# A router's gate with its matrix as TensorE's weights and the turned input moving

## The diff under test

In both routings the operands of the gate's matmul change sides. Before, a tile's 128x125 piece of `xT` was the weight side and the gate's 8 columns moved, so that the logits came out as 125 rows by 8. Now the gate's 128x8 half is the weight side and a group's turned columns move, up to 500 at a time, so that the logits come out as 8 rows by 500 in a PSUM tile of their own (bank 6 in the second routing). ScalarE copies them to `by_gate` in SBUF (`take_gate`), and TensorE turns them back tile by tile, 8x125 to 125x8, into the place that VectorE reads (`turn_back`). On TensorE `turn_back(q - 1)` follows the gate of group q; on ScalarE `take_gate(q - 1)` follows the two copies of group q. The diff of the first routing, in full, and of the second, cut to the part on TensorE:

```diff
--- before.py
+++ after.py
@@ -1482,8 +1482,9 @@
         top, total, place, kept = (sb(f"{k}_r", [P, T], F32) for k in ("top", "total", "place", "kept"))
         where = sb("where_r", [P, T], F32)
         psum = [ps(f"p_r{k}") for k in range(4)]
-        p_gate, p_count, p_total = ps("p_gate"), ps("p_count"), ps("p_total")
-        w_in = sem("w_in_r")
+        p_gate, p_count, p_total, p_by_gate = ps("p_gate"), ps("p_count"), ps("p_total"), ps("p_by_gate")
+        by_gate = sb("by_gate_r", [NE, N], F32)
+        w_in, gate_done, gate_read = sem("w_in_r"), sem("gate_done_r"), sem("gate_read_r")
         rows_done, var_ready, root_done = sem("rows_done_r"), sem("var_ready_r"), sem("root_done_r")
         dve_step = sem("dve_step_r")
         turned, turn_read, gated = sem("turned_r"), sem("turn_read_r"), sem("gated_r")
@@ -1525,12 +1526,21 @@
             @block.scalar
             def _(act):
                 root(nc, act, small[:, 1, :], small[:, 3, :], var_ready, root_done)
+
+                def take_gate(q):
+                    t0, k = QUADS[q]
+                    act.wait_ge(gate_done, q + 1)
+                    nc.scalar.copy(by_gate[:, t0 * P:(t0 + k) * P], p_by_gate[0:NE, 0:k * P]).then_inc(gate_read, 1)
+
                 n = 0
-                for t0, k in QUADS:
+                for q, (t0, k) in enumerate(QUADS):
                     for f in range(F):
                         act.wait_ge(turned, n + 1)
                         nc.scalar.copy(xT[:, f, t0 * P:(t0 + k) * P], psum[n % 4][:, 0:k * P]).then_inc(turn_read, 1)
                         n += 1
+                    if q >= 1:
+                        take_gate(q - 1)
+                take_gate(len(QUADS) - 1)
                 act.wait_ge(exp_asked, 1)
                 nc.scalar.activation(b[:], a[:], ACT.Exp).then_inc(exp_done, 1)
 
@@ -1538,16 +1548,28 @@
             def _(pe):
                 pe.wait_ge(w_in, 32)
 
+                def turn_back(q):
+                    pe.wait_ge(gate_read, q + 1)
+                    t0, k = QUADS[q]
+                    for t in range(t0, t0 + k):
+                        mm = nc.tensor.transpose(p_gate[0:P, t * NE:(t + 1) * NE], by_gate[:, t * P:(t + 1) * P],
+                                                 g.ident[0:NE, 0:NE])
+                    mm.then_inc(gated, 1)
+
                 def gate_quad(q):
                     pe.wait_ge(turn_read, F * (q + 1))
                     t0, k = QUADS[q]
-                    for t in range(t0, t0 + k):
-                        for f in range(F):
-                            mm = nc.tensor.matmul(p_gate[0:P, t * NE:(t + 1) * NE], xT[:, f, t * P:(t + 1) * P],
-                                                  gate[:, f, :], start=(f == 0), stop=(f == F - 1))
-                    mm.then_inc(gated, 1)
+                    if q >= 1:
+                        pe.wait_ge(gate_read, q)
+                    for f in range(F):
+                        mm = nc.tensor.matmul(p_by_gate[0:NE, 0:k * P], gate[:, f, :], xT[:, f, t0 * P:(t0 + k) * P],
+                                              start=(f == 0), stop=(f == F - 1))
+                    mm.then_inc(gate_done, 1)
+                    if q >= 1:
+                        turn_back(q - 1)
 
                 turn_tiles(nc, pe, xn, D, psum, g.ident, turn_read, turned, rows_done, T, gate_quad)
+                turn_back(len(QUADS) - 1)
                 pe.wait_ge(hot_ready, 1)
                 pe.wait_ge(consts, 6)
                 flat = hot[:].rearrange("p t e -> p (t e)")
...
                 pe.wait_ge(small_in, 80)
 
+                def turn_back(q):
+                    pe.wait_ge(gate_read, q + 1)
+                    t0, k = QUADS[q]
+                    for t in range(t0, t0 + k):
+                        mm = nc.tensor.transpose(bank[5][0:P, t * NE:(t + 1) * NE], by_gate[:, t * P:(t + 1) * P],
+                                                 g.ident[0:NE, 0:NE])
+                    mm.then_inc(gated, 1)
+
                 def gate_quad(q):
                     pe.wait_ge(turn_read, F * (q + 1))
                     t0, k = QUADS[q]
-                    for t in range(t0, t0 + k):
-                        for f in range(F):
-                            mm = nc.tensor.matmul(bank[5][0:P, t * NE:(t + 1) * NE], xT[:, f, t * P:(t + 1) * P],
-                                                  wr[:, f, :], start=(f == 0), stop=(f == F - 1))
-                    mm.then_inc(gated, 1)
+                    if q >= 1:
+                        pe.wait_ge(gate_read, q)
+                    for f in range(F):
+                        mm = nc.tensor.matmul(bank[6][0:NE, 0:k * P], wr[:, f, :], xT[:, f, t0 * P:(t0 + k) * P],
+                                              start=(f == 0), stop=(f == F - 1))
+                    mm.then_inc(gate_done, 1)
+                    if q >= 1:
+                        turn_back(q - 1)
 
                 turn_tiles(nc, pe, xn, D, bank[0:4], g.ident, turn_read, turned, rows_done, T, gate_quad)
+                turn_back(len(QUADS) - 1)
                 pe.wait_ge(picked, 1)
                 pe.wait_ge(consts, 6)
                 flat = both[:].rearrange("p t e -> p (t e)")
```

More of the change, by code:

```diff
@@ L2188, in route_second @@
         bank = [ps(f"bank_z{k}") for k in range(8)]
-        small_in = sem("small_in_z")
+        by_gate = sb("by_gate_z", [NE, N], F32)
+        small_in, gate_done, gate_read = sem("small_in_z"), sem("gate_done_z"), sem("gate_read_z")
         rows_done, var_ready, root_done = sem("rows_done_z"), sem("var_ready_z"), sem("root_done_z")
@@ L2231, in _, with take_gate @@
                 root(nc, act, small[:, 1, :], small[:, 3, :], var_ready, root_done)
+                def take_gate(q):
+                    t0, k = QUADS[q]
+                    act.wait_ge(gate_done, q + 1)
+                    nc.scalar.copy(by_gate[:, t0 * P:(t0 + k) * P], bank[6][0:NE, 0:k * P]).then_inc(gate_read, 1)
                 n = 0
-                for t0, k in QUADS:
+                for q, (t0, k) in enumerate(QUADS):
                     for f in range(F):
```

## The program it belongs to

```python
# first expert layer: x is the normalized input (3125, 256), gate_w is (256, 8)
logits = x @ gate_w + gate_b
probs = softmax(logits)
idx = argmax(probs)                       # one expert per node, with a capacity
pos = (cumsum(one_hot, axis=0) * one_hot).sum(-1) - 1
...
# second expert layer: Wr is (256, 8)
mu, var = mean(x), mean((x - mu) ** 2)
xn = (x - mu) * rsqrt(var + EPS) * gamma + beta
logits = einsum('bsd,de->bse', xn, Wr) + br
top_vals, top_idx = top_k(logits, 2)
w = softmax(top_vals)
...
```

## Baseline

| what | before |
|---|---|
| time, median of 3 (lowest to highest) | 2149.2 us (2143.49 to 2157.46) |
| the profiled execution's own time, its span | 2151.36 us, 2149.6 us |
| mean granted TensorE clock over the span | 0.882 |
| TensorE matmul busy, instructions | 1743.0 us (81%), 10492 |
| VectorE busy, ScalarE busy | 957.3 us (45%), 487.6 us (23%) |
| first routing: first transpose, logits read from PSUM | 789.05 us, 820.1 us |
| first routing: VectorE's wait for the gate (line 1546) before it reads the logits | 24.2 us |
| first routing: last tile normalized (line 609) begins | 795.5 us |
| second routing: first transpose, logits read from PSUM | 1767.9 us, 1800.8 us |
| second routing: last tile normalized (line 618) begins | 1783.5 us |

### One profiled run, no edit

The page is one execution under the profiler, slowest core; times in us unless marked ns, Lnnn a source line. Parts: engine busy times, 40 slices in busy tenths (PEclk is TensorE's granted clock), DMA queues, the critical chain, the costliest instruction groups (busy, mean ns, idle before and its releaser), DMA issues. The chain is left out here.

```text
span 2149.6 us, 31188 instructions
## 1 busy us (share of the span) xinstructions
PE 1743.0 (81%) x10492; PEld 1241.8 (58%) x10492; DVE 957.3 (45%) x2175; ACT 487.6 (23%) x1118; POOL 352.7 (16%) x441
## 2 busy tenths in 40 slices
PE   3459999949887674999939999999999715799991
PEld 3458999949887463666624445555444315566660
DVE  8988999956663253444461001110100256233334
ACT  2118888821110210222202000000000101222220
POOL 0103333300000002233110000000000000455550
PEclk7569999969999775999969999999999855899996
DMA  3104444420002540233167543444655061122216
GB/s 86 46 17 131 138 137 139 138 49 1 2 20 84 89 158 20 87 110 111 29 151 189 150 123 101 110 116 126 181 149 149 19 190 50 39 58 58 58 52 179
DMA packets 125024, 206.39 MB, mean 96 GB/s; under 512 B 34382, under 2 KB 102507, under 8 KB 124536
## 3 DMA queue, kind: packets, MB, share of 16 engines
q1 hardware_dynamic: 94608, 175.50, 30.0%
q0 software_dynamic: 25056, 23.92, 4.2%
q10 hardware_dynamic: 5250, 5.54, 0.9%
HBM read 140.65 MB, written 66.59 MB: 96 GB/s over the span
## 5 line engine op out<-in xcount | busy, mean ns | idle before, releaser
L2008 PE MATMUL bank_w<-strips_w,room_w 125*128 125x500 f32 (+1 forms) x700 | 269.2, 546 | 18.5 <-POOL strips_w L1893 16.6
L2008 PE MATMUL bank_w<-strips_w,later_w 125*128 125x500 f32 (+1 forms) x700 | 264.1, 538 | 3.2 <-DVE aggT_w L2071 1.6
L2008 PEld LDWEIGHTS bank_w<-strips_w,room_w 125*128 125x128 f32 x700 | 128.4, 193 | 161.5 <-issue 161.0
L2008 PEld LDWEIGHTS bank_w<-strips_w,later_w 125*128 125x128 f32 x700 | 126.0, 190 | 141.6 <-issue 139.7
L730 DVE TENSOR_TENSOR hot_b<-hot_b,marks 125x1512 bf16<-125x1512 bf16 (+1 forms) x175 | 150.9, 862 | 23.1 <-DVE hot_b L723 0.2
L823 PE MATMUL p_cw<-hot_b 125*125 125x252 bf16 x625 | 151.9, 278 | 9.3 <-ACT h L778 2.9
L826 PE MATMUL p_cw<-hot_b 125*125 125x126 bf16 x1250 | 150.9, 220 | 0.0
L826 PEld LDWEIGHTS p_cw<-hot_b 125*125 125x125 bf16 x1250 | 145.6, 138 | 0.0
L759 POOL COPY degs_now<-marks 125x16 bf16 (+3 forms) x175 | 90.2, 516 | 275.4 <-PE p_cw L826 195.9
L1027 PE MATMUL p_agg<-xparts,counts 125*125 125x192 bf16 x1250 | 110.9, 251 | 14.2 <-PEq L63 14.2
L1027 PEld LDWEIGHTS p_agg<-xparts,counts 125*125 125x125 bf16 x1250 | 109.2, 140 | 14.6 <-issue 14.6
(11 more groups left out here) (417 smaller groups left out, 2720.0 us busy)
## 6 DMA issues: line engine op xcount, KB each, us to landing
strips_w<-weights_dram SPq DMA_DIRECT2D x50, 875.0 KB
strips_w<-weights_dram SPq DMA_DIRECT2D x50, 492.2 KB
weights_dram<-h SPq DMA_DIRECT2D x100, 218.8 KB
w_first<-in_L_ffn_w_dram SPq DMA_DIRECT2D x16, 1024.0 KB
weights_dram<-h SPq DMA_DIRECT2D x75, 164.1 KB
w_all<-in_L_ffn_W_dram SPq DMA_DIRECT2D x16, 512.0 KB
y_u<-results_dram SPq DMA_DIRECT2D x10, 560.0 KB
strips_w<-weights_dram SPq DMA_DIRECT2D x50, 101.6 KB
```

The source lines that it names most:

```text
L2008: mm = nc.tensor.matmul(bank[2 * c + f][:, 0:k * P], rows[:, s, f * 128:(f + 1) * 128], strips[:, n % RING, lo:lo + k * P], start=(s == 0) ...
```

## On the chip

New time over old: 0.9932, so faster.

The changed kernel took 2133.56 us (2130.44 to 2136.98, 7 runs) against 2149.04 us (2143.49 to 2157.46, 7 runs) for the kernel before: 15.5 us less, a ratio of 0.9932 with a 95% interval of 0.9911 to 0.9953.

The account below looks back on a forecast made before the run. The prediction took TensorE at half clock to bound the kernel. Gains of 8 us in the first routing and 7.5 us in the second, all on the path, took 2149 us down 15.5 to about 2134 us, range 2125 to 2150 us.

Parts of the forecast that it names:

- TensorE's granted clock: Both routings: at 0.50 before; it should rise once some 85% of a group is wide passes.
- At an equal clock the change does not pay: Gate of a four-tile group at half clock: 3.4 us against 3.23 us, plus 0.8 us for turning four tiles back.
- The terms, first routing: First routing, first transpose to logits: 23 us in place of 31, a gain of 8 us.
- The work at full clock: First routing on TensorE: 50 transposes of 0.12 us, 25 passes of 0.425 us, 25 turns of about 0.1 us: some 19 us.
- The head at half clock: Start of the first routing: the first 5 us at half clock, bringing 19 us to about 21.5 us.
- The tail: End of the first routing: 1.5 us for the last copy and turn.
- The second routing: Gain of 7.5 us; VectorE's scale and shift hand out tiles until 1784 us, first transposes at half clock.
- All on the path: Both routings: the whole 15.5 us gain was taken to shorten the kernel's time.
- The other side: Both routings: loads and narrow turns keep the clock at 0.50; some 5.5 us more each plus 1.5 us tail, 2163 us.

## Afterwards

### Why the prediction was right

- **The main cause is TensorE's granted clock.** Before, both routings ran at 0.50 of full speed, 1.2 GHz, for 31 and 33 us, though TensorE was recorded as busy without a gap (4.00 us of every 4.00 us window, once the tiles came). With the gate's matrix as the weights and 500 columns moving, the clock went to 1.00, 2.4 GHz, 3.1 us after the first transpose of the first routing, and 8.1 us after that of the second. The proof is a kernel that kept the old layout, with every load and pass, and only padded the moving side from 8 to 128 columns with zeros: its clock rose too, a group of four tiles took 2.60 us for 4.93 us, and the kernel 2123.31 us against 2144.01 us (ratio 0.9897, 0.9874 to 0.9920). At an unchanged clock the same padding saves nothing: a gate group took 3.41 us with it and 3.23 us without, both at half clock. Each kernel was profiled once, but the five profiles agree: the seven routings whose gate begins with 128 or 500 moving columns all reached 1.00, and the three with 8 throughout (two of the kernel before, one where only the first routing was changed) stayed at 0.50. The Trainium skill, TensorE: Matmul & The Clock Gate, "What's actually happening", says that the throttled clock is the default and that activity releases it; the trace agrees in that every routing starts at 0.50 and the clock rises only while TensorE works, and it shows that a TensorE recorded as busy in every window still sat at 0.50 with gate passes of 8 moving columns.
- **At an equal clock the change does not pay.** The forecast was 3.4 us for a group's gate at half clock against 3.23 us before, and the turning back on top. The changed kernel's one group at half clock took 3.14 us, of which the last 0.4 us were already at full clock, which makes about 3.5 us at half clock throughout. At full clock the changed layout takes 3.31 us a group; the old one took 2.60 us with 128 moving columns, and 2.56 us with 8, in a kernel that kept the old layout and padded only the first three groups, while the clock was still up. The gain is the clock's alone, less a price for the layout.
- **The terms, first routing: 23 us forecast, 22.6 us measured.** The work at full clock was forecast as 19 us and is 20.7 us: 50 transposes at 0.126 us (0.12 forecast), 25 passes of 500 columns at 0.44 us (0.425) and 25 turns at 0.13 us (0.1). The head at half clock was forecast as 5 us and was 3.1 us, so that it costs 1.5 us for 2.5. The tail was forecast as 1.5 us. From the end of the last full gate group to the logits, 812.62 to 814.8 us, 2.2 us pass, but nine turns (1.2 us) and the small gate group (0.5 us) in it belong to the other terms, so the tail's own is 0.5 us. The work was 1.7 us more than forecast, the head and the tail 1.0 us less each, and the three errors nearly cancelled: that the time came so close is in part luck. So is the head itself: with the same code in the first routing, and the second left as it was, the clock rose after 4.4 us and the routing took 23.2 us.
- **The second routing** saved 6.9 us for 7.5 forecast. VectorE hands out its tiles over 17 us, and the first transposes are followed by a wait of 1.57 us, in the kernel before as well, so that TensorE was not busy throughout there, as the prediction read it. The clock rises only at 1768.0 us, when the first wide passes have run for 2.8 us: 8.1 us after the first transpose, against the 5 us taken for the first routing.
- **All on the path.** VectorE waits for the logits in both, and the sum of the two savings, 8.45 + 6.9 = 15.4 us, is nearly the 15.5 us of the totals, with some luck: stretches that the change does not touch differ by up to 3.1 us between the two profiles. With the change in the first routing alone its trace shows 23.2 us there, a saving of 7.8 us, and 32.9 us, at 0.50, in the other; its total was 4.8 us lower by the median (3.2 to 9.4 us by the interval), which holds the 7.8 us but does not fix them.
- **The other side** of the forecast, a clock that stays at 0.50 with the new layout too and a time of 2163 us, did not occur: the traces of the changed kernel and of the one changed in the first routing alone both show 1.00 there. What the layout would cost there as a whole was not run; the one group at half clock is all there is of it. The forecast's own terms, 0.17 us a group for the gate and 0.2 us for each of 25 turns, add up to 6.1 us a routing, where it has 5.5 us.

### What to carry to other kernels

When a stretch has TensorE busy without a gap and the granted clock reads 0.50, look at the moving side of its passes before counting them: here passes of 8 moving columns, each with a load of 125, filled the timeline for 31 us while the clock stayed low. First widen the moving side within the time that the next load takes anyway (here 16 passes of 128 zero-padded columns took 1.75 us where 16 of 8 columns took 1.67 us, both at full clock), and only then consider a change of layout with a copy and a turn back, which here gave 15.5 us against 2149.04 us where the padding gave 20.7 us against 2144.01 us, the kernel before having been timed anew beside it. The profiles put the two side by side: the two routings together were 15.4 us shorter with the change and 22.8 us shorter with the padding. Price such a change at both clocks, since its worth can depend on it.

### What the runs showed of the hardware

- Widening a pass from 8 to 128 moving columns behind a 125-column load is nearly free: 0.08 us for 16 passes at full clock. The Trainium skill, TensorE: Matmul & The Clock Gate, "Step-by-step: what each phase is for", has the next weights load while the present matmul runs; the trace agrees, for the weight loads are recorded as busy beside the matmuls all through both gates (1.70 us of 1.70 us with 8 columns, 1.40 us of 1.40 us with 128).
- A raised clock outlasted the wide passes and then went while TensorE worked on without an idle moment. In the kernel that padded only the first three groups it fell 3.9 us after the first narrow pass in one routing, and 6.5 us after it in the other, where 0.3 us of the work was left.
- The start varies. The same 16 transposes opened the first routing in every kernel. The clock rose 3.1 us after the first of them in the changed kernel, before any gate pass; 4.4 us after it where only the first routing was changed; 4.7 us and 5.9 us after it in the two kernels with padding; and not at all in the kernel before. So in the changed kernel's profile the wide gate kept a clock that had risen while only transposes ran, and did not start the rise. That transposes alone can raise it, the graph layer of the kernel before shows as well, where 50 of them ran and the clock rose some 4 us after the first (a mean of 0.77 from 708 to 716 us, 1.00 after it):

```profile
707.74 7.67 PE L872 MATMUL p_g<-ident,xn_g 125*128 125x125 f32 x50 [21.34 <-DMA xn_g<-xn_dram]
```

What sets the start within those microseconds stays open. Rises 2.8 us apart are worth up to 1.4 us of a routing's time, an estimate: 2.8 us of work at half clock is 1.4 us at full.
